# Gated cross attention with a routed expert block: earlier gathers, a smaller first slot table, uneven shared pieces, weights normalised at the experts

### What does this kernel compute?

```python
x = x + tanh(g_xattn[0]) * attention(layernorm(x), ctx, ctx)
# attention: out = V @ sigmoid(Q.T @ K / 8), per sequence
x = x + tanh(g_ffn[0]) * ffn(layernorm(x))

def ffn(flat):                              # E=32 experts, H=128, HS=512
    scores = sigmoid(flat @ gate_w.T)
    sc = scores + bias_corr
    group_scores = top_k(sc.reshape(T, 8, 4), 2)[0].sum(-1)
    # the best 4 of 8 groups stay, then the best 4 experts of those
    topk_w = scores[topk_idx]
    topk_w = topk_w / (topk_w.sum(-1) + 1e-20) * 2.5
    # each expert takes its first 128 tokens in order (CAP)
    h = relu2(xe @ up_w.T)                  # relu2(x) = relu(x) ** 2
    ye = h @ down_w.T
    routed = sum over the 4 experts of topk_w * ye
    shared = relu2(flat @ shared_up_w.T) @ shared_down_w.T
    return routed + shared
```

### What does the change do?

The rows of 8 experts have buffers of their own (in the memory of the normed rows) and 7 gathers are issued ahead of the first scatter, 4 before. The slot table is finished for experts 0 to 7 first, then for the other 24. Shared pieces: 9 between the table steps (11 before), none in expert 0 and the last three, two in experts 5, 9, 13, 17, 21 and 25, one in the others. GpSimd computes the norm of the rows apart from that of a later input group. The weights in a row are no longer normalised by VectorE in the routing; each expert sums the weights of its gathered rows (`weight_sum`), and the output scale goes into `hidden`. At the end both sums are added to the rows one after the other, the groups whose shared part is done go first, and the last group is stored by single tile.

```diff
...
+    XE_RING = 8
+    GATHERS_AHEAD = 7
+    FIRST_TABLE = 8
...
-    GAP = 1, 1, 4, 1, 1, 3
+    GAP = 1, 1, 3, 2, 2
+    TWO_PIECES = 5, 9, 13, 17, 21, 25
...
-        xe = [sb(f"xe_{i}", [P, ROW]) for i in range(RING)]
+        xe = [rows[i // J][:, i % J, :] for i in range(XE_RING)]
...
-            return 1
+            if e == 0 or e > E - 4:
+                return 0
+            return 2 if e in TWO_PIECES else 1
...
+            sp.wait_ge(ye_in_psum, E)
+            load_sum(0, 2)
+            load_sum(0, 3)
             sp.wait_ge(scattered[1], scattered_by(E - 1))
...
+                norm(c, slice(0, J))
+                norm_apply(c)
                 if c + 3 < GROUPS:
                     pool.wait_ge(stats1_ready, c + 5)
-                norm(c, slice(0, 2 * J if c + 3 < GROUPS else J))
-                norm_apply(c)
+                    norm(c, slice(J, 2 * J))
...
-            for e in range(RING):
+            for e in range(GATHERS_AHEAD):
                 gather(e)
             pool.wait_ge(sums_zeroed, 32 * GROUPS)
 
             for e in range(E):
                 scatter(e)
-                if e + RING == E // 2:
+                if e + GATHERS_AHEAD == FIRST_TABLE:
                     pool.wait_ge(table_ready, 2)
-                if e + RING < E:
-                    gather(e + RING)
+                if e + GATHERS_AHEAD < E:
+                    gather(e + GATHERS_AHEAD)
...
+            counts(0)
+            sum_tiles()
+            pe.wait_ge(tile_sums_read, 1)
             fill(GAP[3])
-            sum_tiles()
-            counts(0)
-            pe.wait_ge(tile_sums_read, 1)
+            counts(1)
             fill(GAP[4])
-            counts(1)
-            fill(GAP[5])
...
-                do(V.scalar_tensor_tensor(picked[:, :, :], exp_out[:, :, 0:E], BIG / 2, sc[:, :, :], op0=ALU.is_ge, op1=ALU.mult))
-                do(V.tensor_reduce(pick_sum[:, :], picked[:, :, :], AX.X, ALU.add))
-                do(V.tensor_scalar(pick_sum[:, :], pick_sum[:, :], 1e-20, None, op0=ALU.add))
-                do(V.reciprocal(pick_inv[:, :], pick_sum[:, :]))
-                V.scalar_tensor_tensor(rows[b % ROWS_RING][:, :, D:ROW], picked[:, :, :], wscale[:, 0:1],
-                                       pick_inv[:, :].unsqueeze(2).to_broadcast([P, J, E]), op0=ALU.mult,
+                V.scalar_tensor_tensor(rows[b % ROWS_RING][:, :, D:ROW], exp_out[:, :, 0:E], BIG / 2, sc[:, :, :], op0=ALU.is_ge,
                                        op1=ALU.mult).then_inc(routed, 1)
...
+            count_upto(0, 0, 0, (0, 1))
+            count_upto(0, 2, 1, (0, 1)).then_inc(counted_dve, 1)
...
+            token_ids(slice(0, FIRST_TABLE))
+            count_upto(0, 0, 0, (2, 3)).then_inc(counted_dve, 1)
...
+            token_ids(slice(FIRST_TABLE, E))
+            split_rows_low(V, 2)
...
-                V.tensor_tensor(h_e[r % 2][:, :], relu_e[:, :], relu_e[:, :], ALU.mult).then_inc(he_ready, 1)
+                V.scalar_tensor_tensor(h_e[r % 2][:, :], relu_e[:, :], wscale[:, 0:1], relu_e[:, :], op0=ALU.mult,
+                                       op1=ALU.mult).then_inc(he_ready, 1)
+
+            def weight_sum(e, r):
+
+                do(V.tensor_reduce(pick_sum[:, :], xe[r % XE_RING][:, D:ROW], AX.X, ALU.add))
+                do(V.tensor_scalar(pick_sum[:, :], pick_sum[:, :], 1e-20, None, op0=ALU.add))
+                own.mark(V.reciprocal(pick_inv[:, r % RING:r % RING + 1], pick_sum[:, :]))
...
                     if e + 1 < E:
                         copy_rows_T(e + 1, e + 1)
+                        weight_sum(e + 1, e + 1)
                     weigh(e, e)
...
-                do(V.tensor_tensor(sum_in[0][n % 4], sum_in[0][n % 4], sum_in[1][n % 4], ALU.add))
...
+                    last = V.tensor_tensor(x1_rows, x1_rows, sum_in[i][n % 4], ALU.add)
...
+            for n in late:
+                if n != GROUPS - 1:
+                    own.mark(add_sums(n))
+                if n == GROUPS - 2:
+                    own.mark(add_sums(GROUPS - 1))
+                if n != GROUPS - 1:
+                    add_shared(n, slice(0, J), rows_done)
+                else:
+                    for j in range(J):
+                        add_shared(n, slice(j, j + 1), rows_done)
```

More of the change, by code:

```diff
@@ L114, in gated_xattn_moe_block @@
         exp_out = sb("exp_out", [P, J, E + K])
-        picked = sb("picked", [P, J, E])
-        pick_sum = sb("pick_sum", [P, J])
-        pick_inv = sb("pick_inv", [P, J])
+        pick_sum = sb("pick_sum", [P, 1])
+        pick_inv = sb("pick_inv", [P, RING])
         sel_all = sb("sel_all", [P, TILES + 1, E], bf16)
@@ L151, in gated_xattn_moe_block @@
         logits = [psum[:, 1024 * i:1024 * i + 1024] for i in range(2)]
-        lo_psum = bank[4][:, 0:8]
+        lo_psum = bank[3][:, 256:264]
         params_loaded = sem("params_loaded")
@@ L207, in gated_xattn_moe_block @@
         weights_loaded = [sem(f"weights_loaded_{i}") for i in range(RING)]
-        gathered = [sem(f"gathered_{i}") for i in range(RING)]
+        gathered = [sem(f"gathered_{i}") for i in range(XE_RING)]
         xe_in_psum = sem("xe_in_psum")
@@ L218, in gated_xattn_moe_block @@
         sum_loaded = [[sem(f"sum_loaded_{i}_{k}") for k in range(4)] for i in range(2)]
-        halves_done = sem("halves_done")
+        rows_done = sem("rows_done")
         out_stored = sem("out_stored")
@@ L255, in has, with after_norm, input_norm @@
             return n < count
+        def after_norm(c):
+            return 5 + c + min(c, GROUPS - 3)
+        def input_norm(b):
+            return b + 2 if b < 3 else 2 * b
         def sum_of(e):
@@ L362, in _ @@
             load_sum(0, 1)
+            sp.wait_ge(ye_in_psum, E)
+            load_sum(0, 2)
+            load_sum(0, 3)
             sp.wait_ge(scattered[1], scattered_by(E - 1))
[L364 to L367, removed]
+            for n in range(4):
                 load_sum(1, n)
             for n in range(GROUPS - 1):
-                sp.wait_ge(halves_done, 2 * n + 2)
+                sp.wait_ge(rows_done, J * n + J)
                 sp.dma_start(out_groups[n], rows_all[:, n * J:n * J + J, :]).then_inc(out_stored, 16)
@@ L374, in _ @@
                     load_sum(1, n + 4)
[L375 to L379, removed]
+            for j in range(J):
+                sp.wait_ge(rows_done, TILES - J + j + 1)
+                sp.dma_start(out_groups[GROUPS - 1][:, j, :], rows_all[:, TILES - J + j, :]).then_inc(out_stored, 16)
+            sp.wait_ge(out_stored, 16 * (GROUPS - 1 + J))
         @block.gpsimd
@@ L412, in norm_apply @@
             def norm_apply(b):
-                pool.wait_ge(rstd_ready, b + 5)
+                pool.wait_ge(rstd_ready, after_norm(b))
                 wait(pool, rows_stored[b % ROWS_RING], 16 * (b // ROWS_RING))
@@ L458, in gather @@
             def gather(e):
-                pool.indirect_dma_start(xe[e % RING][:, :], None, tok_rows,
-                                        bass.IndirectOffsetOnAxis(ap=tok_id[:, e:e + 1], axis=0)).then_inc(gathered[e % RING], 16)
+                pool.indirect_dma_start(xe[e % XE_RING][:, :], None, tok_rows,
+                                        bass.IndirectOffsetOnAxis(ap=tok_id[:, e:e + 1], axis=0)).then_inc(gathered[e % XE_RING], 16)
             def scatter(e):
@@ L492, in normed_queries @@
             def normed_queries(b, par, j):
-                act.wait_ge(rstd_ready, b + 2 if b > 0 else 1 + (j > 0))
+                act.wait_ge(rstd_ready, input_norm(b) if b > 0 else 1 + (j > 0))
                 nc.scalar.activation(q4[par][:, j, :], rows_all[:, b * J + j, :],
@@ L614, in _, with count_upto @@
             for half in range(2):
-                last = nc.scalar.copy(telescoped[:, 4 * half:4 * half + 4, :].rearrange("p k q -> p (k q)"), bank[6 + half][:, :])
-            last.then_inc(telescoped_ready, 1)
-            follow(GAP[3])
[L618 to L627, removed]
+                nc.scalar.copy(telescoped[:, 4 * half:4 * half + 4, :].rearrange("p k q -> p (k q)"),
+                               bank[6 + half][:, :]).then_inc(telescoped_ready, 1)
+            def count_upto(r, i, q, ks):
+                act.wait_ge(counts_ready, 4 * r + i + 1)
+                for k in ks:
+                    e = 16 * r + 4 * k + q
+                    last = nc.scalar.activation(compared[:, e, :], bank[4 + q][:, k * P:k * P + P], ACT.Sign,
+                                                scale=-1.0, bias=slot_half[:, 0:1], accum_out=in_sign[:, e:e + 1])
+                return last
+            count_upto(0, 1, 2, (0, 1))
+            count_upto(0, 3, 3, (0, 1)).then_inc(counted_act, 1)
+            count_upto(0, 1, 2, (2, 3)).then_inc(counted_act, 1)
+            count_upto(0, 3, 3, (2, 3)).then_inc(counted_act, 1)
+            follow(GAP[3])
+            count_upto(1, 1, 2, range(4)).then_inc(counted_act, 1)
+            count_upto(1, 3, 3, range(4)).then_inc(counted_act, 1)
```

(104 more changed lines are left out.)

### What did one profiled run look like?

How to read it: one execution, slowest core, us unless ns; L and a number is a source line. 1 busy time by engine, 2 the same in 40 slices (tenths; PEclk the granted TensorE clock), 3 DMA queues, 4 the chain that set the end, 5 groups by cost and what they waited for, 6 DMA issues and landing times.

```text
span 284.9 us, 4720 instructions
## 1 busy us (share of the span) xinstructions
PE 240.8 (85%) x1513; PEld 182.3 (64%) x1513; DVE 183.7 (64%) x699; ACT 129.7 (46%) x231; POOL 135.8 (48%) x168
## 2 busy tenths in 40 slices
PE   0695999798979999999787987988888799999880
PEld 0453566474636658877576766867776687888670
DVE  3265479999997968987473744454546445319595
ACT  2786374747646553648620521233133214453620
POOL 4427360624435055002477777888878777400000
PEclk9999799999979999999999999999999999999995
DMA  6999074968939340635248778777677875599996
GB/s 185 389 398 345 21 221 132 319 188 270 272 114 309 127 169 17 242 127 163 84 113 158 160 170 160 163 163 164 159 156 161 164 159 110 71 385 369 389 403 207
DMA packets 32087, 57.51 MB, mean 202 GB/s; under 512 B 3264, under 2 KB 20416, under 8 KB 32064
## 3 DMA queue, kind: packets, MB, share of 16 engines
q1 hardware_dynamic: 25920, 48.31, 50.2%
q0 software_dynamic: 6144, 8.92, 18.7%
HBM read 35.18 MB, written 22.04 MB: 201 GB/s over the span
## 4 chain that ended last, share of the span: by engine, by line
PE 41%; DMA 18%; POOL 15%; issue 13%; DVE 7%; ACT 3%; SPq 1%; DVEq 0%; POOLq 0%
PE psum L643 11%; PE psum L655 11%; POOL xe L459 7%; DMA sum<-y_e,tok_id 7%; POOL sum L466 6%; PE psum L675 5%; DMA q<-sum 5%; DMA xe<-tok_rows,tok_id 5%; PE psum L750 5%; PE psum L666 4%; PE psum L759 3%; ACT sig_all L624 2%; DVE rows_all L1075 2%; DMA gin<-gates 2%; DVE c L1073 1%
## 5 line engine op out<-in xcount | busy, mean ns | idle before, releaser
L466 POOL DMA_INDIRECT sum<-y_e,tok_id x32 | 52.8, 1650 | 17.1 <-DVE y_e L1045 9.5
L759 PE MATMUL psum<-sdT,hT 128*128 128x256 f32 x256 | 59.2, 380 | 1.3 <-ACT hT L550 1.3
L750 PE MATMUL psum<-xs,su 128*128 128x512 f32 x192 | 51.2, 408 | 1.3 <-ACT relu_h L545 1.3
L759 PEld LDWEIGHTS psum<-sdT,hT 128*128 128x128 f32 x256 | 47.1, 190 | 7.6 <-ACT hT L550 1.8
L459 POOL DMA_INDIRECT xe<-tok_rows,tok_id x32 | 34.3, 1071 | 28.4 <-DVE tok_id L1023 18.9
L643 PE MATMUL psum<-c,q 64*128 64x256 f32 x256 | 38.1, 420 | 9.3 <-ACT q L494 9.3
L564 ACT ACTIVATE xt_all<-psum,tg 128x256 f32<-128x256 f32 x32 | 15.2, 476 | 62.2 <-PE psum L759 62.2
L1045 DVE TENSOR_SCALAR y_e<-psum,xe 128x256 f32<-128x256 f32 x32 | 15.5, 484 | 42.5 <-PE psum L794 35.0
L750 PEld LDWEIGHTS psum<-xs,su 128*128 128x128 f32 x192 | 34.5, 189 | 8.6 <-ACT relu_h L545 1.7
L502 ACT ACTIVATE sig_all<-psum 128x1024 f32<-128x1024 f32 x32 | 32.7, 1023 | 12.5 <-PE psum L643 11.7
L655 PE MATMUL psum<-sig_all,ct 128*64 128x256 f32 x256 | 36.3, 406 | 0.0
(11 more groups left out here) (102 smaller groups left out, 326.8 us busy)
## 6 DMA issues: line engine op xcount, KB each, us to landing
sum<-zeros SPq DMA_DIRECT2D x16, 512.0 KB, 6.7
ct<-expert_w SPq DMA_DIRECT2D x32, 256.0 KB, 3.2
tok_rows<-rows SPq DMA_DIRECT2D x8, 576.0 KB, 3.2
ct<-ctx_cols SPq DMA_DIRECT2D x8, 512.0 KB, 6.3
rows_all<-x SPq DMA_DIRECT2D x7, 512.0 KB, 7.4
c<-ctx_rows SPq DMA_DIRECT2D x7, 512.0 KB, 5.4
out<-rows_all SPq DMA_DIRECT2D x7, 512.0 KB, 8.0
c<-sum SPq DMA_DIRECT2D x4, 512.0 KB, 6.1
```

The costliest lines, as they stand in the source:

```text
L466: pool.indirect_dma_start(sums[sum_of(e)], bass.IndirectOffsetOnAxis(ap=tok_id[:, e:e + 1], axis=0), y_e[e % RING][:, :], None, compute_op ...
L750: last = nc.tensor.matmul(bank[c % 2][:, :], su2[a][:, dc, c * P:c * P + P], rows_part, start=(i == 0), stop=(i == 3 * DC - 1))
L759: last = nc.tensor.matmul(bank[2 + j % 2][:, 0:D], hT[:, c, j * P:j * P + P], sdT[:, c, :], start=(c == 0), stop=(c == HC - 1))
```

### What were the times without the change?

| | |
|---|---|
| median of three runs | 286.3 us |
| the profiled execution | 286.68 us, span 284.9 us |
| TensorE (PE) busy | 240.8 us, 85% of the span |
| VectorE (DVE) | 183.7 us, 64% |
| ScalarE (ACT) | 129.7 us, 46% |
| GpSimd (POOL) | 135.8 us, 48% |
| chain that ended last | PE 41%, DMA 18%, POOL 15%, issue 13% |

### What was predicted before the run?

Three stages were taken to bound the kernel in turn: TensorE in attention, GpSimd's wait for slot numbers in the table, GpSimd in the expert loop. With the end, 3 + 3.5 + 3.5 + 2 = 12 us, 286.3 to 274.3, range 269 to 280.

### What happened to the run time?

Faster: a run takes 3.3% less time than it did.

The changed kernel takes 275.22 us (median of four runs, 274.93 to 277.24) where the kernel before, timed beside it, takes 286.15 us. The ratio is 0.9665, with a 95% interval of 0.961 to 0.9719: 11 us faster. Of the kernel in the experiments with both attention parts put back only one run, 281.30 us, was undisturbed and its profile is of a disturbed run, so only single stretches of it are used.

What follows compares the result with a forecast made beforehand.

Steps and rivals of the forecast that it cites:

- Attention: Attention steps: splitting GpSimd's norm and taking weight arithmetic off VectorE removes 3 us of TensorE's stand-stills before the normed rows' transposes.
- Table of slots: Table stage before the experts: two shared pieces fewer and half the counts for the first table save about 3.5 us.
- Expert loop: Expert loop, bound by GpSimd: three more gathers fall into its idle time before the first scatter, saving about 3.5 us.
- End: After the last scatters: adding the last group's sums before its shared part and storing by single tile saves about 2 us.
- The other side, the weight sum in the path: Expert loop: weight sum between transposes and scatter costs 19 us against 12 gained, 293 us; chance of slower 0.04.

### Why was the prediction right, and which of its terms were not?

The time was forecast at 274.3 us, range 269 to 280, and measured at 275.22. **The main cause is two stretches: attention from the first to the seventh gate product (the scores of a group of tokens) fell from 73.68 to 68.07 us (-5.6), because TensorE no longer stands still there, and the expert loop from the first to the last scatter from 101.91 to 96.54 us (-5.4), mostly because three gathers moved out of it.** With four gathers ahead of the first scatter and all else of the change the kernel took 284.74 us, as much as before, and the loop 103.62 us. Of the four terms of the forecast two were too small and two had the wrong sign.

- **Attention, forecast 3 us, measured 5.6.** The mechanism was right: stand-stills of TensorE before the transposes of the normed rows are gone. Its idle time in the stretch fell from 4.6 to 0.5 us; the forecast had named two stand-stills, 1.63 and 1.75 us, and left out a third of 0.95. The norm was not the larger part. With the norm alone put back the stretch took 69.25 us (1.2 us lost), with the weight arithmetic alone put back 71.38 us (3.3 lost), with both 71.46 us. The remaining 2.2 us lie in one step, read from the traces alone: the stand-still was 0.8 us longer there, and the granted clock fell to 0.55 after it, so that eight products that take 1.01 us took 1.91. The prediction counted stand-stills and not the clock behind them.
- **Start, not forecast, 2.0 us in the profile.** TensorE idles 2.8 us before its first transposes after the change, and 3.5 before it, as the roots that the rows wait for took GpSimd 1.05 us in place of 1.69. The granted clock then fell to 0.50 (the lower of its two levels, 1.2 of 2.4 GHz) in the kernel before and in two of the three kernels timed here that share the changed code up to that point, and stayed at 1.00 in the third and in the changed one. The Trainium skill, TensorE: Matmul & The Clock Gate, in Part 1 on the clock gate, says of the cold stretch that "it's run-variable"; these traces agree, with 1.00 and 0.50 for the same code. From the first transposes to the gate it is 4.31 us at 1.00 and 5.89 in the kernel before, so 1.6 of the 2.0 us are the clock and no merit of the change.
- **Table of slots, forecast 3.5 us, measured a loss of 0.7.** The step that failed is that fewer shared pieces (TensorE's work on the shared part, put between steps of the table) bring the experts forward by their own length. The first gather did come 3.1 us earlier after the seventh gate product, but 3.9 us were given back before the first scatter. Without the piece that stood ahead of the first counts TensorE was busy 2.40 of 5.40 us, and the clock then fell to 0.63: two pieces took 5.95 us in place of 3.46, and the second counts, which gate the first expert, stood behind them. With one of the two pieces moved back ahead of the counts the clock stayed at 1.00, the stretch from gather to scatter was 10.13 us in place of 14.03, and the kernel took 273.97 us. In the kernel with the weight arithmetic put back the clock stayed at 1.00 without that; the two pieces took 3.72 us there and the stretch 11.56, so the clock is over half of the 3.9 us.
- **Expert loop, forecast 3.5 us, measured 5.4.** That GpSimd paces it held: 1.59 us a scatter, 0.99 a gather, 0.30 between them. Three gathers less in the loop are 3.9 us. GpSimd's idle time beyond the 0.30 us gaps is the same in both, 3.4 us. The other 1.4 us are transfers that took longer than usual, by 3.6 us in all before and 2.2 after: each gather over 1.1 us and each scatter over 1.7 us began while VectorE added or subtracted two tensors of 128x1024. The prediction had no term for that, and no part of the change aims at it, so these 1.4 us are luck. Nor was the hole before the first scatter filled: it is 5.26 us after seven gathers, 4.44 before, as the first gather came 10.70 us earlier and the first scatter only 6.84.
- **End, forecast 2 us, measured a loss of 0.8.** From the last scatter's issue to the end it was 39.3 us before and 40.1 after, and 39.8 to 41.0 in every experiment. The step that failed is that the end hangs on TensorE's last piece. That ended at 260.0 us, 13.5 us before the end (8.0 before the change), while the sums were still being loaded. The windows of the kernel before and after show the DMA engines full over 27 us of it (us, busy us per engine, then clock, DMA share of 1.03 and 1.02, GB/s):

```profile
249.75:277.00 27.25, 25.81 (x116) 21.43 (x114) 18.15 (x16) 12.68 (x25) 0.00 (x0) 1.00 1.03 386
```

```profile
240.00:267.00 27.00, 18.68 (x84) 15.46 (x82) 18.95 (x16) 8.66 (x17) 0.00 (x0) 0.92 1.02 376
```

  Eight groups of two loads and one store of 512 KB are 12.6 MB, by estimate 33 us at these 376 GB/s. From the landing of the last scatter the end did get 1.7 us shorter (35.2 to 33.5), but that landing took 6.64 us in place of 4.14, with four loads of sums issued beside it, where there were two before. With the norm put back it took 3.81 us beside the same four loads, so the cause of the slow landing stays open.
- **The other side, the weight sum in the path,** did not come: its three instructions take 0.5 us (0.18, 0.15 and 0.17) and lie under TensorE's work. Without them the loop was no shorter, 99.02 against 96.54 us; there 3.0 us more went into transfers that met VectorE's long instructions.

So the sum was right because errors met: 2.6 and 1.9 us too little in attention and loop, 4.2 and 2.8 too much in table and end, and 2.0 us from the start that no term held. That it came within 1 us is luck.

### What carries over to other kernels?

A queue that issues transfers back to back is shortened by moving its work to where it idles. Filler taken from between short dependent steps of TensorE can cost more than its length, when the clock falls in the gap and the next real work stands behind it: look at the granted clock there, not only at the busy time. Where GpSimd issues indirect transfers back to back, look at which of them begin under a long VectorE instruction on two tensors: here each one hit was up to 1.05 us longer than usual. An end in which the DMA engines are full is bound by its transfers: TensorE finished 17 us sooner here, and the end was as long as before (finer stores were not tried alone).

### What was not expected of the hardware?

- The same code gave a granted clock of 1.00 in some traces and 0.50 in others between 30 and 32 us, after an idle time of 2.81 us; the stretch up to the first gate product then differed by up to 3.3 us (32.87 and 36.20).
- A GpSimd instruction on 128x8 elements took 1.12 us in place of 0.25 while VectorE ran a subtraction of two tensors. The Trainium skill, GPSIMD Engine Reference, in the Specifications, says that GpSimd's interfaces to the on-chip memory SBUF are shared with VectorE and contend with instructions of two inputs there; the trace agrees.
- Gathers of 128 rows took 0.99 us as a rule and up to 2.04 us when they began while VectorE added or subtracted two tensors of 128x1024; all 24 over 1.1 us in the eight traces did, and ended 0.85 to 0.88 us after VectorE. One that began 0.04 us ahead of such an instruction took 0.99 us.
